# Expert tiles of a mixture-of-experts kernel: a slot's rows released at the sum, with gate and token number copied aside

## The chip, the cores and the metric

The kernel runs on one core of a Trainium2 chip. The metric is the device time of one execution in microseconds; of several executions the median is taken. A trace of one profiled execution goes with it.

## The reference

A block on x of shape (16, 256, 16, 16): x is normalised over its 256 channels and goes through an attention-weighted graph convolution, which is added to x. Then each of the 4096 tokens (256 channels) is normalised and goes through 8 experts of which the two best count, with weights from a softmax over two router logits. This second part, cut to what matters:

```python
gate_vals, gate_idx = jax.lax.top_k(x_flat @ router_w, 2)
gate_w = jax.nn.softmax(gate_vals, axis=-1)
h = gelu(einsum('nd,edf->enf', x_flat, w1) + b1[:, None, :])
out = einsum('enf,efd->end', h, w2) + b2[:, None, :]
res = x_flat[None] + out
expert_out = layernorm(res) * gamma[:, None, :] + beta[:, None, :]
y = einsum('end,ne->nd', expert_out, gates)      # then t = t + y
```

The inner width is 1024, the model width N is 256.

## The kernel before, in words

The first 375 us or so (two phases that the change does not touch) compute the convolution batch by batch, write x plus the convolution to `out` in HBM, and sort the tokens by expert: each token is written twice into a table `xbuf` in HBM, once for each of its experts, as a row of 260 floats: 256 normalised values, then its gate in column N and its token number (as an integer) in column N+1.

The last phase walks over the table in NT = 39 tiles: NPAIR = 32 full tiles of 256 rows, then 7 half tiles of 128 rows (`halves(s)` is 2 or 1). Each tile belongs to one expert. A tile's rows live in one of NB = 4 slots `xrow`, and the expert's gamma, beta and output bias, each spread to all 128 partitions, in one of four slots `gb` (384 KB of transfer). Every engine runs the same loop over steps (`tiles`, L250). In step s the tile s is in its first half, and the tile m = s - 1 in its second half. What each engine does in step s, in its order:

- SP (L343): waits until the scatter-adds of all tiles before s have landed (`s_add`, `added(s)`, L346), loads the rows of tile s+3 (L320, `load_rows`) into the slot that tile s-1 has left, then the parameter rows of tile s+3 (L326, `load_gb`). There are four tiles' loads ahead of the loop.
- PE (L552): mm1, 48 matrix products (L569) of tile s; the transposes (L542) of the rows of tile s+1, for which it waits until those rows have landed; then mm2 of tile m, 24 matrix products (L586) for each half, into banks 6 and 7.
- ACT (L698): gelu twice per chunk of tile s (L708, L709), then the high part of the split of the rows of tile s+1 (L690).
- DVE (L1095): four subtractions that make the low part of h of tile s (L1101), the low part of the split of tile s+1 (L1089); then for tile m the sum of the rows and the bias (L1109), the sum with mm2 from PSUM and its statistics for each half (L1113 to L1117), the variance (L1119), the centring with gamma (L1121); it waits for the reciprocal root (`s_mpw`), scales and adds beta (L1125), waits until the scatter-add two tiles back has landed (L1128), since it owns the same buffer `yo`, and multiplies by the gate out of `xrow` into `yo` (L1130).
- POOL (L1218): waits until the scatter-adds of all tiles before m have landed (L1223), then for the variance; takes it to the power -1/2 (L1225, here called pow); waits for `yo`, and adds its rows to `out` with an indirect transfer for each half (L1229), whose list of rows is the column of token numbers in `xrow`. Each half raises `s_add` by 16.

Two scatter-adds must not be under way at once, as a token's two rows go to the same row of `out`; L1223 sees to that. A slot of `xrow` is read to the end of its tile's scatter-add: values at L1109, gate at L1130, token numbers at L1229.

Each engine works through its own instructions in order, so a wait holds back everything behind it on that engine. SP and POOL have a DMA queue of their own each, and both run on the core's 16 DMA engines.

Of the kernel before, what the change touches and what calls it, by code (L numbers as in the profile page):

```python
# [27 lines left out]
I32 = mybir.dt.int32  # L28
U32 = mybir.dt.uint32
# [6 lines left out]
N = 256  # L36
# [40 lines left out]
def metaformer_kernel(nc, xin, pack, wall, ebc, out):  # L77
    with ExitStack() as ctx:
# [3 lines left out]
        def sem(name):  # L82
            return ctx.enter_context(nc.semaphore(name))
# [20 lines left out]
        def carve(n, dt=F32):  # L104

            at = used[0]
            used[0] += n
            assert used[0] <= WORK, used[0]
            v = work[:, at:at + n]
            return v if dt == F32 else v.bitcast(dt)  # L110
# [80 lines left out]
        mst = carve(12).rearrange("p (a s) -> p a s", a=2)  # L191
        mmv = carve(4).rearrange("p (a s) -> p a s", a=2)
        mvv, mrs = carve(2), carve(2)
        tab_c = work[:, 3 * E * N:3 * E * N + NT * 2 * E]
        tcn = work[:, 3 * E * N + NT * 2 * E:3 * E * N + NT * 2 * E + 14 * E + NT]
        tab = sb("tab", [P, 2 * NT + E], I32)
# [34 lines left out]
            sem("xT_mm"), sem("xT_hi"), sem("xT_lo"), sem("mm1"), sem("gelu"), sem("h_lo"), sem("mm2"))  # L231
        s_res, s_mvar, s_mpw, s_yo = (sem("res"), sem("res_var"), sem("res_rstd"), sem("y_rows"))
        s_add, s_zero = sem("added"), sem("padding_out")

        def steps(step_loop, step):

# [24 lines left out]
        def halves(s):  # L261

            return 1 if beyond(s, NPAIR) else 2

        def added(s):

            return 32 * NPAIR + 16 * (s - NPAIR) if beyond(s, NPAIR) else 32 * s

        def first(v, n=1):
            return isinstance(v, int) and v < n  # L270
# [11 lines left out]
        @block.sync  # L282
        def _(sp):
            xa = xin.rearrange("b (h p) n -> p b h n", p=P)
            for g in range(4):
                if g == 2:
                    sp.dma_start(cst[:], pack).then_inc(s_pack, 16)
                sp.dma_start(xall[:, 4 * g:4 * g + 4], xa[:, 4 * g:4 * g + 4]).then_inc(s_xa[g], 16)
            sp.wait_ge(s_half, POOL_SET)
            sp.dma_start(out[TOK:TOK + TILE, :].rearrange("(a p) n -> p a n", p=P), pad[:, :, 0:N]).then_inc(s_zero, 16)  # L290

            def step(f, q):
                a, f, k, d = batches(f)
                if f is not None:
                    for j in range(4):
                        if not first(f):
                            sp.wait_ge(s_wlo, 4 * f + j - 3)
                        elif j == 2:
                            sp.wait_ge(s_lh, 1)
                        sp.dma_start(stage[j], wall[bass.ds(4 * f + j, 1)].rearrange("a p c -> p (a c)")).then_inc(  # L300
                            s_wst[j], 16)
                if k is not None:
                    if not first(k):
                        sp.wait_ge(s_x1s, 16 * k)
                    sp.wait_ge(s_x1, k + 1)
                    sp.dma_start(out[bass.ds(k * N, N), :].rearrange("(h p) n -> p h n", p=P),
                                 xall[:, bass.ds(k, 1)].rearrange("p b h n -> p (b h) n")).then_inc(s_x1s, 16)

            steps(sp.Fori, step)

            sp.wait_ge(s_ncol, 1)
            for e in range(E // 2):
                pad_tile(sp, e)
            sp.wait_ge(s_tab, 1)

            def first_row(s):
                return sp.value_load(tab[0:1, bass.ds(s, 1)], min_val=0, max_val=E * CAP)

            def load_rows(row, q, w=2):
                sp.dma_start(xrow[q][:, 0:w, :],  # L320
                             xbuf[bass.ds(row, w * P), :].rearrange("(a p) c -> p a c", p=P)).then_inc(s_row[q], 16)

            def load_gb(t, j):
                e = sp.value_load(tab[0:1, bass.ds(t + NT, 1)], min_val=0, max_val=E - 1)
                rows_e = ebc.rearrange("(g e) n -> g e n", g=3)[:, bass.ds(e, 1), :].rearrange("g e n -> g (e n)")
                sp.dma_start(gb[j], rows_e.partition_broadcast(P)).then_inc(s_gb[j], 16)  # L326

            firsts = [first_row(t) for t in range(NB)]
            sp.wait_ge(s_wlo, 4 * B)
            sp.wait_ge(s_pads, 16 * E)  # L330
            sp.wait_ge(s_sc, 64 * B + 32)

            load_rows(firsts[0], 0)
            load_rows(firsts[1], 1)
            sp.wait_ge(s_x1s, 16 * B)
            load_gb(0, 0)
            load_rows(firsts[2], 2)
            load_gb(1, 1)
            load_rows(firsts[3], 3)
            load_gb(2, 2)  # L340
            load_gb(3, 3)

            def tile_step(s, m, j, u):  # L343
                if m is None or s is None or beyond(s, NT - 3):
                    return
                sp.wait_ge(s_add, added(s))  # L346
                load_rows(first_row(s + 3), (j + 3) % NB, halves(s + 3) if isinstance(s, int) else 2)
                load_gb(s + 3, (j + 3) % NB)

            tiles(sp, tile_step)  # L350
            sp.wait_ge(s_add, added(NT))
# [365 lines left out]
        def _(dve):  # L717
# [377 lines left out]
            def tile_step(s, m, j, u):  # L1095
                q, p, o = j % 2, 1 - j % 2, (j + NB - 1) % NB
                if s is not None:
                    ws = halves(s) * P
                    for h in range(FC // 2):
                        dve.wait_ge(s_g, FC // 2 * s + h + 1)  # L1100
                        tt(hlo[q][:, 2 * h:2 * h + 2, 0:ws], bank[h][:].rearrange("p (c k) -> p c k", c=2)[:, :, 0:ws],  # L1101
                           hhi[q][:, 2 * h:2 * h + 2, 0:ws], ALU.subtract).then_inc(s_lo, 1)
                    if not first(s) and not beyond(s, NT - 1):
                        split_x(p, s + 1)
                if m is not None:
                    ga, be = gb[o][:, 0, :], gb[o][:, 1, :]
                    dve.wait_ge(s_gb[o], 16 * (u + (j + NB - 1) // NB))
                    r, w = r0[p], halves(m)
                    tt(r[:, 0:w], xrow[o][:, 0:w, 0:N], gb[o][:, 2:3, :].broadcast_to([P, w, N]), ALU.add)  # L1109
                    dve.drain()  # L1110
                    for a in range(w):
                        dve.wait_ge(s_mm2, 2 * m + a + 3 - w)
                        tt(r[:, a, :], r[:, a, :], bank[6 + a][:, 0:N], ALU.add).then_inc(s_res, 2 // w)  # L1113
                        dve.drain()
                        dve.bn_stats(mst[:, a, :], r[:, a, :])
                        dve.drain()
                        dve.bn_aggr(mmv[:, a, :], mst[:, a, :])  # L1117
                    dve.drain()
                    ts(mvv[:, 0:w], mmv[:, 0:w, 1], 1e-6, None, ALU.add).then_inc(s_mvar, 1)  # L1119
                    for a in range(w):  # L1120
                        stt(r[:, a, :], r[:, a, :], mmv[:, a, 0:1], ga, ALU.subtract, ALU.mult)  # L1121
                    dve.drain()
                    dve.wait_ge(s_mpw, m + 1)
                    for a in range(w):
                        stt(r[:, a, :], r[:, a, :], mrs[:, a:a + 1], be, ALU.mult, ALU.add)  # L1125
                    dve.drain()
                    if not first(m, 2):
                        dve.wait_ge(s_add, added(m - 1))  # L1128
                    for a in range(w):
                        last = ts(yo[p][:, a, :], r[:, a, :], xrow[o][:, a, N:N + 1], None, ALU.mult)  # L1130
                    last.then_inc(s_yo, 1)

            tiles(dve, tile_step)
# [2 lines left out]
        def _(pool):  # L1136
# [81 lines left out]
            def tile_step(s, m, j, u):  # L1218
                q, p, o = j % 2, 1 - j % 2, (j + NB - 1) % NB
                if m is not None:  # L1220
                    w = halves(m)
                    if not first(m):
                        pool.wait_ge(s_add, added(m))  # L1223
                    pool.wait_ge(s_mvar, m + 1)
                    pool.tensor_tensor(mrs[:, 0:w], mvv[:, 0:w], mvh[:, 0:w], ALU.pow).then_inc(s_mpw, 1)  # L1225
                    pool.wait_ge(s_half, POOL_SET)
                    pool.wait_ge(s_yo, m + 1)
                    for a in range(w):
                        pool.indirect_dma_start(out=out, out_offset=bass.IndirectOffsetOnAxis(xrow[o][:, a, N + 1:N + 2].bitcast(U32), 0),  # L1229
                                                in_=yo[p][:, a, :], in_offset=None, compute_op=ALU.add).then_inc(s_add, 16)  # L1230

            tiles(pool, tile_step)
# [49 lines left out]
```

## Time and profile before

| | us |
|---|---|
| median of 3 runs | 808.9 |
| lowest and highest of them | 808.0 and 811.86 |
| span of the profiled execution (first to last instruction) | 808.9 |
| its own time | 810.81 |

Busy shares over the span: PE 88%, PE weight loads 75%, DVE 69%, ACT 52%, POOL 39%. The mean granted TensorE clock was 0.942 of full speed. The expert phase takes the part from about 375 us on; the half tiles begin at 727.9 us.

How to read it: a busy time is the time in which an engine had an instruction under way. A wait is put down to what ended it. The chain of waits follows back from the last instruction to whatever released each step, and so shows what the end hangs on. Times of transfers run from issue to landing, when their semaphore is raised.

### The profile page before, as it was taken

The page shows a single profiled execution, that of the slowest core. Times are in us where ns is not written, and L with a number is a line of the kernel's source. Part 1 is how long each engine was busy: PE and PEld are TensorE (multiplying, and loading weights), DVE is VectorE, ACT ScalarE, POOL GpSimd, SP SyncE. Part 2 cuts the span into 40 slices and gives each one's busy share as a digit, 9 for nine tenths or more (in the row PEclk, how much of TensorE's full clock was granted, in tenths as well). Part 3 has the DMA queues.
Part 4 walks back from the last instruction along what each step waited for, and adds up shares of the span by engine and source line. Part 5 has one row for each costly group of instructions (what it writes and reads, how often), then busy time and mean ns, then how long its engine had stood idle before and what let it go on. Part 6 is the DMA issues. An engine that isn't in the chain of part 4 may idle for free.

```text
span 808.9 us, 20331 instructions
## 1 busy us (share of the span) xinstructions
PE 709.8 (88%) x5673; PEld 603.7 (75%) x5674; DVE 556.7 (69%) x1877; ACT 417.1 (52%) x1063; POOL 314.4 (39%) x314
## 2 busy tenths in 40 slices
PE   1758999999999999822999999999999999998882
PEld 0636887877778877621899989889899989997661
DVE  6952677776777777554577777777777777776453
ACT  2414655655565655401755665555666555564460
POOL 4302245545565545642033333333333333334222
PEclk9968999999999999955999999999999999999897
DMA  9001033332233333216654454454555444544531
GB/s 330 33 28 52 23 96 119 105 104 91 91 116 125 109 97 100 93 66 192 72 62 92 93 82 84 86 81 80 89 88 82 85 85 85 76 91 89 71 67 20
DMA packets 59448, 73.42 MB, mean 91 GB/s; under 512 B 4945, under 2 KB 48977, under 8 KB 59281
## 3 DMA queue, kind: packets, MB, share of 16 engines
q1 hardware_dynamic: 44928, 53.77, 27.4%
q0 software_dynamic: 13392, 18.10, 12.7%
q10 hardware_dynamic: 1088, 1.07, 0.4%
q8 instruction: 20, 0.33, 0.2%
q14 instruction: 20, 0.16, 0.1%
HBM read 48.24 MB, written 24.68 MB: 90 GB/s over the span
## 4 chain that ended last, share of the span: by engine, by line
PE 67%; DVE 11%; issue 6%; DMA 5%; ACT 5%; POOL 2%; DVEq 2%; ACTq 0%; SPq 0%; POOLq 0%
PE bank L586 21%; PE bank L569 21%; PE bank L503 10%; PE bank L422 2%; PE bank L542 2%; DMA o<-wlo_x,work 2%; DVE work L764 2%; DMA o<-work 2%; PE bank L497 1%; PE bank L443 1%; PE bank L453 1%; PE bank L408 1%; PE bank L432 1%; DMA wlo_x<-xin 1%; ACT work L628 1%
## 5 line engine op out<-in xcount | busy, mean ns | idle before, releaser
L708 ACT ACTIVATE work<-bank,cst 128x256 bf16<-128x256 f32 (+1 forms) x312 | 156.8, 503 | 168.4 <-PE bank L569 168.4
L586 PE MATMUL bank<-whi,work 128*128 x1136 | 194.1, 278 | 4.8 <-issue 3.3
L569 PE MATMUL bank<-wlo_x,whi 128*128 128x256 bf16 (+1 forms) x1248 | 192.3, 264 | 0.1
L569 PE MATMUL bank<-wlo_x 128*128 128x256 bf16 (+1 forms) x624 | 160.7, 264 | 0.0
L586 PE MATMUL bank<-wlo_x,work 128*128 x568 | 157.6, 277 | 0.0
L709 ACT ACTIVATE bank<-bank,cst 128x256 f32<-128x256 f32 (+1 forms) x312 | 150.5, 482 | 0.0
L1101 DVE TENSOR_TENSOR work<-bank,work 128x512 bf16<-128x512 f32 (+1 forms) x156 | 96.1, 639 | 52.4 <-ACT bank L709 52.3
L586 PEld LDWEIGHTS bank<-whi,work 128*128 128x128 bf16 x1136 | 112.1, 100 | 21.5 <-issue 7.3
L569 PEld LDWEIGHTS bank<-wlo_x,whi 128*128 x1248 | 117.0, 98 | 14.2 <-issue 0.3
L1225 POOL TENSOR_TENSOR work<-work,mvh 128x2 f32<-128x2 f32 (+1 forms) x39 | 31.9, 818 | 187.7 <-DVE work L1119 172.7
L503 PE MATMUL bank<-work 128*128 128x256 f32 x384 | 92.4, 392 | 0.0
L503 PEld LDWEIGHTS bank<-work 128*128 128x128 f32 x384 | 71.6, 193 | 13.8 <-ACT work L628 4.0
L1229 POOL DMA_INDIRECT o<-wlo_x,work x36 | 56.6, 1572 | 52.3 <-DVE wlo_x L1130 44.1
L1229 POOL DMA_INDIRECT o<-work x35 | 54.9, 1569 | 49.5 <-DVE work L1130 44.7
L1184 POOL DMA_INDIRECT xbuf<-work x64 | 63.8, 996 | 22.1 <-issue 17.1
L569 PEld LDWEIGHTS bank<-wlo_x 128*128 x624 | 61.2, 98 | 6.0
L1177 POOL TENSOR_TENSOR wlo_x<-work,whi 128x512 f32 (+1 forms) x48 | 54.9, 1158 | 23.7 <-DVE work L963 20.5
L586 PEld LDWEIGHTS bank<-wlo_x,work 128*128 128x128 bf16 x568 | 56.6, 100 | 7.4
L1113 DVE TENSOR_TENSOR work<-work,bank 128x256 f32<-128x256 f32 x71 | 29.9, 421 | 32.7 <-PE bank L586 27.8
L1192 POOL TENSOR_TENSOR work<-work 128x2 f32<-128x2 f32 x16 | 11.5, 721 | 95.0 <-DVE work L931 95.0
L542 PE MATMUL bank<-cst,work 128*128 128x128 f32 x144 | 23.7, 285 | 24.9 <-DMA work<-xbuf 23.4
L1125 DVE SCALAR_TENSOR_TENSOR work<-work 128x256 f32<-128x256 f32 x71 | 31.6, 481 | 15.6 <-POOL work L1225 15.6
(199 smaller groups left out, 1169.3 us busy)
## 6 DMA issues: line engine op xcount, KB each, us to landing
work<-ebc SPq DMA_DIRECT2D x39, 384.0 KB, 6.7
work<-wall SPq DMA_DIRECT2D x48, 256.0 KB, 2.7
work<-xbuf SPq DMA_DIRECT2D x35, 260.0 KB, 2.7
wlo_x<-xin SPq DMA_DIRECT2D x4, 1024.0 KB, 11.3
cst<-wall SPq DMA_DIRECT2D x16, 256.0 KB, 3.0
o<-wlo_x SPq DMA_DIRECT2D x16, 256.0 KB, 2.2
cst<-pack SPq DMA_DIRECT2D x1, 2033.0 KB, 13.2
xbuf<-pad ACTq DMA_DIRECT2D x4, 260.0 KB, 3.8
```

Of the source, the lines that this page charges most:

```text
L503: last = pe.matmul(bank[4][:, h * N:(h + 1) * N], z[:, n % 2, h, n // 2, :], am[:, n // 2, n % 2, :], start=(n == 0), stop=(n == 2 * KC - 1))
L542: last = pe.transpose(bank[4][:, d * TILE + a * P:d * TILE + (a + 1) * P], xrow[q][:, a, d * P:(d + 1) * P], ident)
L569: last = pe.matmul(hp, wt[:, col:col + P], xt[q][:, d, 0:w], start=(n == 0), stop=(n == 5))
L586: last = pe.matmul(bank[6 + a][:, 0:N], ht[p][:, c, a * P:(a + 1) * P], wt[:, col:col + N], start=(n == 0), stop=(n == 3 * FC - 1))
L708: act.activation(hhi[q][:, c, 0:w], hp, ACT.Gelu, bias=b)
L709: last = act.activation(hp, hp, ACT.Gelu, bias=b)
L1101: tt(hlo[q][:, 2 * h:2 * h + 2, 0:ws], bank[h][:].rearrange("p (c k) -> p c k", c=2)[:, :, 0:ws], hhi[q][:, 2 * h:2 * h + 2, 0:ws], ALU.su ...
L1125: stt(r[:, a, :], r[:, a, :], mrs[:, a:a + 1], be, ALU.mult, ALU.add)
L1177: pool.tensor_tensor(wlo_f[:, at], stage[j], whi_f[:, at], ALU.subtract).then_inc(s_wlo, 1)
L1184: pool.indirect_dma_start(out=xbuf, out_offset=bass.IndirectOffsetOnAxis(idx[p][:, h, s:s + 1].bitcast(U32), 0), in_=rows[p][:, h, s, :], ...
L1225: pool.tensor_tensor(mrs[:, 0:w], mvv[:, 0:w], mvh[:, 0:w], ALU.pow).then_inc(s_mpw, 1)
L1229: pool.indirect_dma_start(out=out, out_offset=bass.IndirectOffsetOnAxis(xrow[o][:, a, N + 1:N + 2].bitcast(U32), 0), in_=yo[p][:, a, :], i ...
```

## The change

The sum L1109 stays where it is; behind it DVE copies the gate and the token number of the tile out of `xrow` into a small tile `gi` (one of two, in turn) and raises a new semaphore `s_rr`. The multiplication by the gate and the scatter-add's list read `gi`. SP waits for `s_rr` ahead of the row load, and for the scatter-adds ahead of the parameter load alone. The wait that keeps two scatter-adds apart moves from POOL, ahead of pow, to DVE, ahead of L1130; the older wait of L1128 moves up, ahead of the copies.

```diff
+        gi = [carve(4).rearrange("p (a c) -> p a c", a=2) for _ in range(2)]
...
+        s_rr = sem("xrow_read")
...
             def tile_step(s, m, j, u):
                 if m is None or s is None or beyond(s, NT - 3):
                     return
+                sp.wait_ge(s_rr, s)
+                load_rows(first_row(s + 3), (j + 3) % NB, halves(s + 3) if isinstance(s, int) else 2)
                 sp.wait_ge(s_add, added(s))
-                load_rows(first_row(s + 3), (j + 3) % NB, halves(s + 3) if isinstance(s, int) else 2)
                 load_gb(s + 3, (j + 3) % NB)
...
                     tt(r[:, 0:w], xrow[o][:, 0:w, 0:N], gb[o][:, 2:3, :].broadcast_to([P, w, N]), ALU.add)   # DVE
+                    if not first(m, 2):
+                        dve.wait_ge(s_add, added(m - 1))
+                    dve.tensor_copy(gi[p][:, 0:w, 0], xrow[o][:, 0:w, N])
+                    dve.tensor_copy(gi[p][:, 0:w, 1].bitcast(I32), xrow[o][:, 0:w, N + 1].bitcast(I32)).then_inc(s_rr, 1)
                     dve.drain()
...
-                    if not first(m, 2):
-                        dve.wait_ge(s_add, added(m - 1))
+                    if not first(m):
+                        dve.wait_ge(s_add, added(m))
                     for a in range(w):
-                        last = ts(yo[p][:, a, :], r[:, a, :], xrow[o][:, a, N:N + 1], None, ALU.mult)
+                        last = ts(yo[p][:, a, :], r[:, a, :], gi[p][:, a, 0:1], None, ALU.mult)
                     last.then_inc(s_yo, 1)
...
                     w = halves(m)               # POOL
-                    if not first(m):
-                        pool.wait_ge(s_add, added(m))
                     pool.wait_ge(s_mvar, m + 1)
...
                     for a in range(w):
-                        pool.indirect_dma_start(out=out, out_offset=bass.IndirectOffsetOnAxis(xrow[o][:, a, N + 1:N + 2].bitcast(U32), 0),
+                        pool.indirect_dma_start(out=out, out_offset=bass.IndirectOffsetOnAxis(gi[p][:, a, 1:2].bitcast(U32), 0),
```

## Rows read from the trace of the kernel before

**Rows 1.** Windows: stretch, length, busy us of PE, PEld, DVE, ACT, POOL; PEclk, DMA

```profile
650.00:700.00 50.00, 50.00 (x460) 45.00 (x459) 38.26 (x91) 28.97 (x78) 16.82 (x13) 1.00 0.45 84
728.00:765.00 37.00, 29.80 (x312) 24.27 (x310) 21.53 (x61) 18.25 (x68) 12.55 (x10) 0.88 0.49 81
765.00:808.90 43.90, 25.01 (x255) 19.98 (x253) 18.52 (x53) 13.30 (x50) 10.95 (x10) 0.81 0.30 45
```

**Rows 2.** The page's head

```profile
span 808.9 us, 20331 instructions
```

**Rows 3.** Waits from 400 to 728 us: us in total, times, longest

```profile
POOL work L1225 <- DVE work L1119: 151.5, 30, 31.5
...
DVE work L1101 <- ACT bank L709: 41.6, 60, 0.8
...
DVE work L1113 <- PE bank L586: 10.1, 30, 1.0
```

**Rows 4.** Waits from 728 to 809 us

```profile
POOL work L1225 <- DMA o<-work: 9.5, 3, 3.8
...
PE bank L542 <- DMA work<-xbuf: 7.7, 5, 2.5
...
POOL work L1225 <- DMA o<-wlo_x,work: 5.4, 2, 3.2
```

**Rows 5.** Chain that ended last, from 728 us: start us, us, what

```profile
744.70 4.83 DMA o<-work
...
750.88 0.36 DVE wlo_x L1130
...
752.04 6.69 DMA o<-wlo_x,work
...
759.47 2.17 DMA work<-xbuf
...
761.68 0.44 PE bank L542 x2
762.12 0.42 issue
...
767.00 0.68 PE bank L569 x12
...
772.52 4.47 PE bank L586 x24
...
779.94 0.36 DVE work L1130
...
781.07 5.25 DMA o<-work
...
787.56 0.36 DVE wlo_x L1130
...
788.72 4.66 DMA o<-wlo_x,work
...
795.74 3.80 DMA o<-work
...
800.79 0.36 DVE wlo_x L1130
```

**Rows 6.** Timeline of PE: first mm1 of steps 37 and 38

```profile
776.82 0.28 PE L569 MATMUL bank<-wlo_x,whi 128*128 128x128 bf16 x2
...
783.28 0.28 PE L569 MATMUL bank<-wlo_x,whi 128*128 128x128 bf16 x2
```

**Rows 7.** Groups by line on DVE, 400 to 728 us: count, busy us, mean ns

```profile
L1119 DVE TENSOR_SCALAR work<-work 128x2 f32<-128x2 f32 x30 | 5.1, 169 | 2.3
```

**Rows 8.** Timeline of SP's queue: the parameter load of tile 36

```profile
760.56 0.37 SPq L326 DMA_DIRECT2D work<-ebc  x1
```

**Rows 9.** Landing of all 39 row loads, L320

```profile
DMA to landing us min/median/max: 2.0/2.7/11.6
```

**Rows 10.** DMA issues from 377.2 to 378.3 us: a row load behind a parameter load

```profile
work<-xbuf SPq DMA_DIRECT2D x1, 260.0 KB, 7.8
```

## The prediction

> **What bounds the kernel now.** I read the windows first, to see which stretch is worth anything. While the 32 full expert tiles run, PE is busy for all of a 50 us window, at a granted clock of 1.00 [rows 1]. From 728 us on, where the seven half tiles run, PE is busy for 29.80 of 37.00 us and then for 25.01 of 43.90, at 0.88 and 0.81 [rows 1]. So a change of buffers can earn only in those last 81 us of the 808.9 us span [rows 2].
>
> The waits, cut at the same place, say why. Before 728 us POOL's pow (L1225) waited 30 times of 30 for DVE's variance and never for a scatter-add [rows 3]: the scatter-add before it had always landed, and no PE wait stands there at all. After 728 us pow waits 3 and 2 times for a scatter-add, 14.9 us together, and PE waits 5 times for a row load, 7.7 us [rows 4]. The half tiles, then, hang on two rings:
> - The row ring. A landed scatter-add of tile m lets SP load the rows of tile m+4 (SP's step m+1), PE transposes them in its step m+3 and runs mm2 of tile m+2 behind them, and that tile's scatter-add lands. One round moves the work on by two tiles.
> - The add ring. A scatter-add lands, pow runs, L1125 and L1130 make the rows, and the next scatter-add starts.
>
> The chain of waits prices both [rows 5]. I write "yo" for the start of L1130. From yo to the scatter-add's start: 781.07 - 779.94 = 1.13 us. The scatter-adds themselves took 6.69 us (tile 32), 5.25 (35), 4.66 (36) and 3.80 (37): they get shorter as the 384 KB parameter loads stop, the last of which goes with tile 35. From landing to the next yo: 781.07 + 5.25 = 786.32, yo at 787.56, so 1.24 us.
>
> Row ring, one round: landing at 758.73, row load issued 0.74 later, 2.17 to land, 0.04 to the transposes, 0.44 for them, 0.42 of issue, 4.47 for mm2, 2.95 from its end (776.99) to yo (779.94), 1.13, then 6 for the scatter-add: 18.4 us for two tiles, 9.2 each. The yos of tiles 32 and 35 lie 779.94 - 750.88 = 29.1 us apart, 9.7 a tile. The ring is the bound there, with some loss. From tile 35 on the add ring is: 1.24 + 1.13 + 4.66 = 7.0 and 1.24 + 1.13 + 3.80 = 6.2 from yo to yo.
>
> PE's own floor is far lower. In step 37 the row was there in time, and from its first mm1 to that of step 38 PE took 783.28 - 776.82 = 6.46 us [rows 6]. Of this mm1 is 4 x 0.68 = 2.7 [rows 5], transposes and issue 0.86, and mm2 the rest, 2.9. Behind a row stall mm2 took 4.47 instead: after PE had sat idle the clock was granted at its lower level, 1.2 of 2.4 GHz, for a while (0.88 and 0.81 as means).
>
> **The change, part by part.**
>
> The copies. Two tensor_copies of 128x2 a tile on DVE, behind the sum and ahead of the wait for mm2. The nearest row is L1119, 128x2, at 169 ns [rows 7]; below, a copy could cost nothing extra, above, I take L1130's 0.36 us for 128x256 [rows 5], since a strided pick of two columns can't move more than that. So 0.34 a tile, between 0 and 0.72. The cover is DVE's waiting: in 30 full tiles it waited 41.6 us for ACT's gelu and 10.1 us for mm2 [rows 3], 1.72 us a tile. Cost: nothing. If the cover were gone, it would be 39 x 0.34 = 13 us. The new wait ahead of the copies, for the scatter-add two tiles back, costs nothing: L1130 of the tile before already stood behind that landing.
>
> The moved wait. Pow no longer waits for the scatter-add; L1130 does, on DVE. What is queued behind L1130 on DVE is the next tile's h_lo and split, which ACT and PE wait for; but DVE stood at that place before too, one instruction earlier, waiting for pow. So the block ends sooner, and from landing to yo it is about 0.1 us in place of 1.24: the add ring shortens by 1.14 a link. In full tiles nothing changes, as no landing was late.
>
> The row load. SP now asks for the sum (s_rr) before the load, and for the scatter-add only before the parameter load. But SP works in order: the load for tile m+5 stands behind the wait for the landing of m and behind the parameter load of tile m+4. So a row isn't released at its sum in the half tiles, but one landing earlier than before, and its transfer runs behind 384 KB on the same queue, where until now it ran ahead of it. From landing to row issue: 0.74 + 1.09 (759.47 to 760.56) [rows 5, 8] = 1.8 us. For the load itself the bounds are 2.0 us, the shortest of L320, always at the head of its queue, and 11.6, its longest [rows 9]. I take 7.3: the start of the stage has a load with one parameter load just ahead, and it took 7.8 with 260 KB [rows 10]; a half row has 130. The Trainium skill, page "DMA: Bandwidth & Descriptors", section "Queues, rings and completion order", speaks against the change here: each DMA engine takes the descriptors of one queue's ring in their order, so a row load gets no turn until the parameter rows ahead are through. By the tail's usual 2.1 us for a load the sum below would come to -8.5 us, by ring order to -6.0; the 7.8 us row is on the rule's side.
>
> So row of m+5 landed = landing of m + 9.1, and by that way, with mm2 at 4.47: yo of m+3 = landing of m + 9.1 + 0.04 + 0.44 + 0.42 + 4.47 + 2.95 = landing + 17.4 us. The new ring moves three tiles a round.
>
> The parameter load. It follows the landing by 0.74 as before minus the row load ahead, so 1.1 earlier, never later. It starts some 0.5 us ahead of the scatter-add then, so I keep 6.7 us for a scatter-add beside it. Below, the chain's 5.25 beside an older one; above, 8.8, one row load of 2.1 more.
>
> **The sum, yo by yo.** Tile 31's last scatter-add now shares the engines with a row load more, and starts 0.3 earlier: landed at 750.5 (749.53 before; bounds 749.2 and 751.6). Yo 32 at 750.6. Yo 33 by the add ring: 750.6 + 0.1 + 1.13 + 6.7 = 758.5. Yo 34: add ring 766.4, row ring 750.5 + 17.4 = 767.9, so 767.9. Yo 35: row 37 is there at 758.4 + 9.1 = 767.5, no stall; add ring with 5.5 (the parameter load by then 2 us ahead): 774.6. Yo 36: row 38 at 766.3 + 9.1 = 775.4, a stall of 1 us, 775.4 + 8.3 = 783.7. Yo 37: add ring 783.7 + 1.23 + 4.66 = 789.6, PE 789.8. Yo 38: 789.8 + 1.23 + 3.80 = 794.8. It was at 800.79 [rows 5], and what follows is untouched: -6.0 us. About half of it is given back in tiles 33 to 36 and the rest in the last two links.
>
> The profiled execution had 808.9 us as its span and 810.81 as its own time, which becomes 804.8. The median of the three runs shown is 808.9, so the execution is a usual one, 0.2% above; on the median I predict 802.9 us. A measurement of this kernel can tell about 0.5%, 4 us, from no change (the three runs spread over 3.9).
>
> **The rivals.**
>
> Rows come quickly. If the load slips in between the parameter packets and needs some 3 us, the row ring is gone and the add ring alone sets the half tiles: 750.6, 758.5, 766.4, 774.3, then 780.8 (5.25), 787.3 (PE's 6.46) and 792.3: -8.5 in all, 800.4 us. For it speaks that the queue is idle half the time; against it the 7.8 [rows 10]. With every scatter-add at 5.25 beside the loads yo 38 comes at 788 to 789: -12, 797 us, the low end.
>
> Only the add ring gains. If the load behind the parameter rows takes the 11.6 of the start, yo of m+3 is landing + 21.7, and with 7.8 from yo to landing a round is 29.5 for three tiles, 9.8 each, no better than the 9.7 of now. Then only the last three links give back 1.14 each: -3.4 us, 805.5, inside what counts as no change. For it: the engines there also carry the scatter-adds. Against it: that 11.6 had more than one load ahead.
>
> Slower. DVE becomes the bound of the full tiles. The place is the stretch from L1109 to L1113; it decides from 1.72 us a tile on for copies, wait and semaphore together, where h_lo comes late, and with it PE. At 2.1 us it would cost 32 x 0.4 = 12.8, less the 6 gained: 815.7 us. For it: DVE is the next busiest engine there, 38.26 of 50 us [rows 1]. Against it: two copies would have to cost six times the 0.34.
>
> That the change doesn't do what it says is half in my forecast: rows are held by SP's order, not by their sum.
>
> **How the numbers follow.** The forecast has 57 in 100, fast rows 17, the add ring alone 21, DVE as the bound 5. The range runs from 797 (fast rows with short scatter-adds) to 808 (the add ring alone, with the spread of the runs on top), and leaves out the slower case and some outliers, 2 in 10. Faster by over 0.5% means under 804.9: nearly all of the forecast (53), all of the fast rows, and a few of the add ring alone: 0.73. Within 0.5%: 0.22. Slower: 0.05.
>
> **What would show it.** Right: PE's row waits after 728 us fall from five to one or two; pow waits for no scatter-add, and L1130 does, four times or more; the row loads' median rises from 2.7 us to above 5; yo to yo is 7 to 8.5 us in tiles 33 to 36; the windows before 728 us stay as they are. Wrong: a PE wait or a clock below 1.00 in the full tiles (DVE's cost), row loads near 2.7 us (then it is faster than I say) or near 11 (then there is little).

## The result, and the profile after

The changed kernel took 803.54 us in the median of 20 runs, the kernel before 811.62: a ratio of 0.990, 95% interval 0.988 to 0.992. The forecast was 6.0 us less, 0.74%. The medians lie 8.1 us apart, 6.4 to 9.7 by the interval, a little more than the forecast. The span of the profiled execution went from 808.9 [rows 2] to 802.8 us, 6.1 less. What follows is read from this one pair of traces; they do not show where the other 2 us of the medians went.

The windows of the changed kernel, with the columns of [rows 1]:

```profile
650.00:700.00 50.00, 50.00 (x461) 44.99 (x459) 38.98 (x101) 28.38 (x76) 16.95 (x13) 1.00 0.56 80
...
728.00:765.00 37.00, 32.82 (x351) 26.37 (x350) 23.27 (x74) 18.63 (x70) 12.55 (x10) 0.95 0.47 75
765.00:802.80 37.80, 21.66 (x223) 16.58 (x219) 17.58 (x59) 12.81 (x49) 11.44 (x10) 0.88 0.30 52
```

The full tiles are what they were, PE busy throughout: from the yo of tile 5 to that of tile 30 it took 272.96 us before and takes 272.96 now. In the half tiles PE is busy for more of a shorter stretch, at a higher granted clock. The waits from 728 to 805 us, against [rows 4]:

```profile
POOL work L1230 <- DVE work L1126: 15.9, 7, 4.1
...
DVE wlo_x L1137 <- DMA o<-work: 7.7, 4, 3.5
...
DVE work L1137 <- DMA o<-wlo_x,work: 5.4, 2, 2.9
...
PE bank L545 <- DMA work<-xbuf: 2.4, 3, 1.4
```

Pow (now L1230) waits 7 times of 7 for DVE's variance. The wait for the scatter-add stands on L1137, the multiplication by the gate, six times and 13.1 us; the row waits on PE went from five and 7.7 us to three and 2.4. The chain that ended last, from 728 us, against [rows 5]:

```profile
744.51 6.20 DMA o<-work
...
750.74 0.37 DVE wlo_x L1137
...
751.90 7.16 DMA o<-wlo_x,work
...
759.09 0.37 DVE work L1137
...
760.22 7.38 DMA o<-work
...
769.47 5.74 DMA work<-xbuf
...
779.03 4.07 PE bank L572 x48
...
790.68 3.92 DMA o<-work
794.60 0.02 issue
794.62 0.36 DVE wlo_x L1137
```

From a landing to the next yo it is now 0.02 to 0.03 us (794.60 to 794.62; before 1.24). The exception is yo 37, 0.76 us behind its landing; the chain reaches it through the row load of 769.47 and PE. But the scatter-adds beside parameter loads became longer: 7.16 and 7.38 us where 6.69 and 6.06 had been. The yos, one by one:

| tile | before | predicted | changed |
|---|---|---|---|
| 32 | 750.88 | 750.6 | 750.74 |
| 33 | 760.49 | 758.5 | 759.09 |
| 34 | 769.96 | 767.9 | 767.62 |
| 35 | 779.94 | 774.6 | 775.97 |
| 36 | 787.56 | 783.7 | 783.77 |
| 37 | 794.62 | 789.8 | 789.55 |
| 38 | 800.79 | 794.8 | 794.62 |

The ends agree; the steps between don't quite: predicted were links of 7.9, 9.4, 6.7, 9.1, 6.1 and 5.0 us, measured 8.4, 8.5, 8.4, 7.8, 5.8 and 5.1.

The row loads, in the list of DMA issues (count, size of one, median us to landing):

```profile
work<-xbuf SPq DMA_DIRECT2D x35, 260.0 KB, 6.1
```

The copies, in DVE's timeline of a full tile:

```profile
726.32 0.68 DVE L1112 TENSOR_TENSOR work<-work 128x512 f32<-128x512 f32 x1
726.91 0.16 DVE L1115 COPY work<-work 128x2 f32<-128x2 f32 x1
726.99 0.16 DVE L1116 COPY work<-work 128x2 int32<-128x2 int32 x1
727.32 0.42 DVE L1120 TENSOR_TENSOR work<-work,bank 128x256 f32<-128x256 f32 x1 [0.17 <-issue]
```

and the waits of the full tiles, against [rows 3]:

```profile
DVE work L1104 <- ACT bank L712: 40.6, 60, 0.8
...
DVE work L1120 <- PE bank L589: 2.3, 6, 1.4
```

From the sum to the first addition of mm2 it is 1.00 us now, 0.83 in a tile of the kernel before: the copies cost 0.17 a tile. They came out of the wait for mm2, which fell from 10.1 to 2.3 us in 30 tiles.

### The profile page after: what moved, and what is told of

Read it like the earlier page. It is cut to its first block, busy times and chain, and to the rows that moved or that the text cites. A ratio compares the mean times of both kernels' runs of the same rounds, so it can differ in the third digit from the quotient of the medians.

```text
span 802.8 us, 20399 instructions
## 1 busy us (share of the span) xinstructions
PE 708.5 (88%) x5673; PEld 601.3 (75%) x5674; DVE 561.4 (70%) x1955; ACT 416.9 (52%) x1063; POOL 315.4 (39%) x314
## 4 chain that ended last, share of the span: by engine, by line
PE 70%; DVE 10%; issue 6%; DMA 5%; ACT 4%; DVEq 2%; POOL 2%; SPq 0%; ACTq 0%; POOLq 0%
PE bank L572 22%; PE bank L589 22%; PE bank L506 11%; PE bank L425 2%; DMA o<-work 2%; PE bank L545 2%; DVE work L767 2%; PE bank L500 1%; PE bank L446 1%; PE bank L456 1%; PE bank L411 1%; PE bank L435 1%; DMA work<-xbuf 1%; DMA wlo_x<-xin 1%; ACT work L631 1%
## 5 line engine op out<-in xcount | busy, mean ns | idle before, releaser
L572 PE MATMUL bank<-wlo_x,whi 128*128 128x256 bf16 (+1 forms) x1248 | 195.3, 264 | 1.1 <-DVE wlo_x L1092 0.9
L589 PE MATMUL bank<-whi,work 128*128 x1136 | 189.9, 274 | 5.5 <-issue 4.8
L572 PE MATMUL bank<-wlo_x 128*128 128x256 bf16 (+1 forms) x624 | 162.6, 264 | 0.0
L589 PE MATMUL bank<-wlo_x,work 128*128 x568 | 155.6, 274 | 0.0
L572 PEld LDWEIGHTS bank<-wlo_x,whi 128*128 x1248 | 115.0, 98 | 18.5 <-issue 2.3
L1230 POOL TENSOR_TENSOR work<-work,mvh 128x2 f32<-128x2 f32 (+1 forms) x39 | 33.5, 860 | 166.1 <-DVE work L1126 166.1
L506 PE MATMUL bank<-work 128*128 128x256 f32 x384 | 94.1, 397 | 0.0
L1191 POOL DMA_INDIRECT xbuf<-work x64 | 63.7, 995 | 22.1 <-issue 17.1
L604 ACT ACTIVATE work<-wlo_x,work 128x256 f32 (+1 forms) x56 | 29.8, 589 | 20.7 <-DVE work L760 18.7
```

The source lines that it names most:

```text
L506: last = pe.matmul(bank[4][:, h * N:(h + 1) * N], z[:, n % 2, h, n // 2, :], am[:, n // 2, n % 2, :], start=(n == 0), stop=(n == 2 * KC - 1))
L572: last = pe.matmul(hp, wt[:, col:col + P], xt[q][:, d, 0:w], start=(n == 0), stop=(n == 5))
L589: last = pe.matmul(bank[6 + a][:, 0:N], ht[p][:, c, a * P:(a + 1) * P], wt[:, col:col + N], start=(n == 0), stop=(n == 3 * FC - 1))
L1191: pool.indirect_dma_start(out=xbuf, out_offset=bass.IndirectOffsetOnAxis(idx[p][:, h, s:s + 1].bitcast(U32), 0), in_=rows[p][:, h, s, :], ...
```

## The experiments

Beside the ratio of whole runs I use the stretch from the yo of tile 30 to that of tile 38 in each trace, which leaves the drift of the earlier phases out. It was 69.2 us before (one trace), 62.5 in the changed kernel's first trace, 63.1 and 63.7 in the traces of its two repeats as a control; so a difference of 1 us in it says little.

| kernel | yo 30 to yo 38, us | ratio to before, 95% interval |
|---|---|---|
| the wait moved, rows as before | 68.7 | 0.9985, 0.995 to 1.002 |
| rows early, the wait as before | 66.0 | 0.993, 0.990 to 0.997 |
| row load ahead of parameter load, twice | 61.7, 61.8 | 0.989, 0.985 to 0.993; 0.991, 0.988 to 0.994 |
| parameters of tiles 35 to 38 early | 58.9 | 0.985, 0.981 to 0.990 |
| the same, in steps 28 to 31 | 64.7 | 1.0005, 0.997 to 1.004 |
| the same, one in four steps | 59.6 | 0.988, 0.984 to 0.992 |
| 12 more copies a tile | 63.7 | 0.987, 0.983 to 0.992 |
| 36 more copies a tile | 65.4 | 1.022, 1.017 to 1.028 |
| the changed kernel again, twice | 63.1, 63.7 | 0.989, 0.985 to 0.993; 0.991, 0.988 to 0.993 |

**The wait alone.** The kernel before, with

```diff
-                    if not first(m, 2):
-                        dve.wait_ge(s_add, added(m - 1))
+                    if not first(m):
+                        dve.wait_ge(s_add, added(m))
...
-                    if not first(m):
-                        pool.wait_ge(s_add, added(m))
                     pool.wait_ge(s_mvar, m + 1)
```

> The kernel before with one part of the change alone: the wait that keeps two scatter-adds apart stands on DVE ahead of L1130 and no longer on POOL ahead of pow; rows are released at the scatter-add as before. Two rings (my theory): the row ring stays the bound up to tile 35, so PE still waits for a row load five times and the yos of tiles 32 to 35 stay some 9.5 us apart; only the last three links shorten by 1.14 us: 3.4 us less, a ratio of 0.996. Rival, the wait alone did it: 6 us less or more, 0.990, with few row waits. Rival, the rows alone did it: 1.000.

The time stayed, and the row waits with it (waits from 730 to 811 us):

```profile
PE bank L542 <- DMA work<-xbuf: 8.2, 4, 2.9
```

The last three links took 18.7 us together (20.9 before), but from yo 30 to yo 35 it took 50.0 us where it had been 48.4: the earlier tiles gained nothing. What held them comes out of the next run. The wait alone is worth little.

**The rows alone.** The changed kernel, with

```diff
-                    if not first(m):
-                        dve.wait_ge(s_add, added(m))
...
+                    if not first(m):
+                        pool.wait_ge(s_add, added(m))
                     pool.wait_ge(s_mvar, m + 1)
```

> The changed kernel with one part undone: pow waits on POOL for the scatter-add before, as it did; rows are released at the sum, gate and token number are copied aside. Two rings: PE's row waits go, but the add ring has its 1.24 us from landing to yo back, and with scatter-adds of 7.2 us a link is 1.24 + 1.13 + 7.2 = 9.6 us in tiles 33 to 36, as slow as the row ring was: a ratio of 1.000, between 0.997 and 1.002. Rival, the rows alone did it: 0.990.

Here my theory missed: 0.993, and 3.2 us of the stretch. By whole runs, this can't be told from the whole change (0.990 to 0.997 against 0.988 to 0.992); by the traces it can, 66.0 us against 62.5 to 63.7. The chain says where the 9.6 us a link went:

```profile
751.13 6.57 DMA o<-wlo_x,work
757.78 0.59 POOL work L1230
...
760.08 6.14 DMA o<-work
...
768.62 5.94 DMA o<-wlo_x,work
...
776.93 5.50 DMA o<-work
...
784.83 3.81 DMA o<-wlo_x,work
```

The scatter-adds start later after a landing and take less, and land as far apart as in the changed kernel: 757.70, 766.22, 774.56 and 782.43, so 8.5, 8.3 and 7.9 us, against 8.5, 8.4 and 7.8 there (landings at 759.06 and 767.60; the next two by the yos they released, 775.97 and 783.77). Both parts of a link shift against each other, and its length is that of something else which starts at the landing: the parameter load. It is issued some 0.7 us after the landing and takes 6.5 to 6.8, and the scatter-add beside it lands 0.7 to 1.4 us after it. SP's queue in this run, and the list of issues from 749 to 776 us:

```profile
758.43 0.37 SPq L328 DMA_DIRECT2D work<-ebc  x1
...
work<-ebc SPq DMA_DIRECT2D x4, 384.0 KB, 6.6
```

What pow costs ahead of the scatter-add is hidden behind that. So the moved wait gains only in the links before tile 33 and in the last two, 3.5 us in all by these two traces, which with the 3.2 of this run makes the 6.7 of the change.

The kernel before has the same ring, with the row load in it as well. SP's queue and POOL there:

```profile
751.36 0.37 SPq L326 DMA_DIRECT2D work<-ebc  x1
...
769.51 0.37 SPq L326 DMA_DIRECT2D work<-ebc  x1
...
771.11 1.58 POOL L1229 DMA_INDIRECT o<-wlo_x,work  x1 [1.75 <-DVE wlo_x L1130]
```

The parameter load goes out 1.83 us after the landing (749.53 to 751.36, 758.73 to 760.56 [rows 8]), behind the row load, and takes 6.4 to 6.7. The scatter-adds of tiles 32, 33 and 34 start 0.68, 1.06 and 1.60 us after its issue, and land 0.68, 0.73 and 0.72 us after it has landed, so 9.20, 8.95 and 8.93 us behind the landing before. PE's row waits, and the slow mm2 behind them, delayed the later two of these starts and not the landings; only tile 35, whose yo came 3.3 us after a landing, was late by them. In the run with the wait alone the same holds: tile 34's scatter-add starts at 773.09, 0.09 us ahead of the parameter load, and still lands 0.69 after it.

So "rows early" changes two things: rows come sooner, and the parameter load goes out 1.1 us sooner after a landing, as the row load no longer stands ahead of it. From landing to landing, tiles 32 to 34 gained 0.2, 0.4 and 0.6 us here, and tile 35, where the row wait had counted, 1.8. No run turns the order round and leaves the release of the rows as it was, so how the 3.2 us divide between the two is not shown.

**The row load ahead of the parameter load.** The changed kernel, with SP's step

```diff
...
-                sp.wait_ge(s_add, added(s))
-                load_gb(s + 3, (j + 3) % NB)
...
+                if not first(s, 2) and not beyond(s, NT - 2):
+                    sp.wait_ge(s_add, added(s - 1))
+                    load_gb(s + 2, (j + 2) % NB)
```

> The changed kernel with SP's order turned round: in step s the row load of tile s+3 waits for the sum alone, and the parameter load of tile s+2 comes behind it, after the landing of tile s-2 as now. So a row load no longer stands behind a parameter load. If ring order is what makes the row load take 6.1 us at the median, it falls to below 3, and PE's last row waits go. Add ring as the bound (my theory of the changed kernel): yo to yo in tiles 33 to 36 stays 1.23 us plus the scatter-add, which loses a row load from its side and goes from about 7.2 to 6.7: some 2 us less than the changed kernel, ratio to before 0.987. Rival, the row load is the bound of the changed kernel: 4 us less or more, 0.985 or below. Rival, the parameter load alone sets the scatter-add's length: as the changed kernel, 0.990.

```profile
work<-xbuf SPq DMA_DIRECT2D x35, 260.0 KB, 2.7
...
work<-xbuf SPq DMA_DIRECT2D x4, 130.0 KB, 5.2
```

In the full tiles the median row load is back at 2.7 us; in the half tiles the load before its own is still under way, but PE waits for no row any more. The stretch is 0.8 us shorter than the first trace of the changed kernel and 2 below the last. The scatter-adds beside parameter loads did not shorten as expected: they took 7.2, 7.6, 6.9 and 6.7 us, as in the changed kernel, though the last two had no row load beside them any more. So the second rival came true, that the parameter load alone sets their length. A repeat was made beside a control:

> The kernel with the row load ahead of the parameter load, once more beside the control. Its trace had 61.7 us from yo of tile 30 to yo of tile 38, 0.8 to 1.4 below the changed kernel, with no row wait left on PE. If the row load behind the parameter load costs the changed kernel no more than that, the two agree within 0.2%. Rival, the row load is its bound: 0.5% below the control.

0.991 against 0.991. So the row load behind the parameter load was not what bound the changed kernel as a whole; at the resolution of whole runs it cost nothing. The one link that it set is the last but one, 5.8 us in its first trace (5.4 in the others) and 5.1 here.

**Parameter rows early.** The kernel of the last experiment, with places of their own for the parameter rows of tiles 35 to 38, loaded from ACT in its first four steps:

```diff
+                if first(s, 4):
+                    k = act.value_load(tab[0:1, 2 * NT - 4 + s:2 * NT - 3 + s], min_val=0, max_val=E - 1)
...
+                    act.dma_start(gbh[s], rows_k.partition_broadcast(P)).then_inc(s_gbh, 16)
...
+                    g = gbh[m - NT + 4] if beyond(m, NT - 4) else gb[o]
```

> The order of the run before this one, and the parameter rows of the last four tiles (35 to 38) have places of their own and are loaded from ACT's queue during the first four tiles, so that no parameter load runs beside the scatter-adds of tiles 32 to 38. If the scatter-adds beside parameter loads are the bound of the changed kernel, they fall from about 7 us to 3.9, a link of the add ring to 5.1, and PE's 6.46 us a step becomes the bound: yo of tile 38 about 750.7 + 5 x 6.5 + 5.1 = 788, a span of 796, ratio 0.982. Rival, the length of a scatter-add there has nothing to do with the parameter load: 0.987 to 0.990.

The scatter-adds of tiles 32 to 38 fell to 3.8 and 3.9 us at the median (issues from 753 to 800 us):

```profile
o<-wlo_x,work POOLq DMA_INDIRECT x4, 3.8
o<-work POOLq DMA_INDIRECT x3, 3.9
```

So the parameter load was what made them long. The stretch is 3.6 us shorter than in the changed kernel, not 6.6 (the ratio, 0.985, has an interval that overlaps the changed kernel's): the links are 5.5, 7.3, 7.7, 7.5, 7.7 and 5.0 us, and PE is their bound, at a floor that I had taken too low. Its chain:

```profile
767.84 2.78 PE bank L594 x24
...
770.63 4.04 PE bank L577 x48
...
775.33 2.79 PE bank L594 x24
...
778.20 4.12 PE bank L577 x48
```

mm1 (L577) takes 4.0 to 4.2 us here, and the windows give 1.00 as the granted clock for the whole of it. The start of the phase lost time: PE was busy for 8.80 of the 10 us from 410 on, with the DMA engines busy for a share of 0.91 (10.00 and 0.53 in the changed kernel), and the yo of tile 30 came at 734.9 (732.1, and 731.7 and 730.1 in its repeats). The early loads are the likely cause of PE's 1.2 us; no run shows it.

**The same loads, late.** On SP's queue, one in each of steps 28 to 31:

```diff
+                if beyond(s, NPAIR - NB) and not beyond(s, NPAIR):
+                    load_gb(s + 7, gbh[s - NPAIR + NB], s_gbh)
```

> As the run with early parameter rows, but the four loads for tiles 35 to 38 go out on SP's queue, one in each of the steps 28 to 31 (the last four full steps are written out for it), so that the start of the expert phase stays free of them. From yo of tile 30 to yo of tile 38 the early-parameter run took 58.9 us, the changed kernel 62.5: here 58.9 again, and nothing lost at the start: a span near 799, ratio to before 0.986. The new bound is PE: in that run 7.5 to 7.7 us a half tile at full clock, not the 6.46 of my prediction. Rival, the loads in steps 28 to 31 hold up scatter-adds or rows of the full tiles: PE waits before tile 32 and 0.990 or more.

The rival came true. The waits from 690 to 765 us:

```profile
DVE wlo_x L1149 <- DMA o<-work: 10.6, 3, 5.7
DVE work L1149 <- DMA o<-wlo_x,work: 9.7, 2, 5.3
...
PE bank L580 <- DVE wlo_x L1100: 6.7, 3, 4.6
```

Two parameter loads a tile make the scatter-adds of the full tiles 27 to 30 8.1 to 11.6 us long. DVE stands at the multiplication by the gate (L1149) for them, 20.3 us, and PE waits behind it for the split of the next tile's rows (L1100). All that the half tiles gained is lost there: 1.0005.

**The same loads, spread.** One in every fourth step, from step 7 to step 19:

```diff
+            def hold(i):
+                e = sp.value_load(tab[0:1, bass.ds(i + NT + NT - 5, 1)], min_val=0, max_val=E - 1)
...
+                sp.dma_start(held[:, bass.ds((i - 1) * (3 * N), 3 * N)], rows_e.partition_broadcast(P)).then_inc(s_gbh, 16)
```

> As the two runs with early parameter rows, but the four loads for tiles 35 to 38 are spread out, one in every fourth step from step 7 to step 19, on SP's queue, into a place in the constants that the expert phase leaves free. Neither the start nor the last full tiles have more to carry. If the parameter loads beside the scatter-adds are what bounds the half tiles of the changed kernel, yo of tile 30 to yo of tile 38 takes 59 us here (62.5 and 63.1 in the changed kernel's two traces), PE keeps 50.00 of 50 us before tile 32, and the whole is some 3.5 us below the changed kernel: ratio to before 0.985, 0.004 below the control. Rival, even one such load in four steps holds up the full tiles as in steps 28 to 31: no better than the control.

The stretch is 59.6 us, as expected, and the full tiles from 410 us on stay at PE's floor. The ratio, 0.988, lies 0.002 below the control's, and their intervals overlap: a version better than the change as a whole is not shown. Its trace lost time at the start, where no such load runs yet; the timeline of PE:

```profile
398.81 0.39 PE L604 MATMUL bank<-whi,work 128*128 x2 [3.39 <-issue]
```

At the same place the changed kernel's traces have 1.55, 2.33 and 1.09 us; what held PE there the profile doesn't show.

**The cover of the copies.** The changed kernel with 12, then 36 more copies a tile, whose results nothing reads:

```diff
+                    for c in range(36):
+                        dve.tensor_copy(dup[:, 0:w, c], xrow[o][:, 0:w, N])
```

> The changed kernel with twelve more copies of a gate column a tile, into places that nothing reads. In the changed kernel's trace a copy of 128x2 follows its neighbour after 0.075 us, so they take 0.9 us a tile. DVE still waited 40.6 us for ACT and 2.3 for PE in 30 full tiles, 1.43 us a tile. If that waiting is the cover, nothing shows: the full tiles keep PE at 50.00 of 50 us, the time is that of the changed kernel within 0.5%. Rival, DVE has no such cover: 0.9 x 32 = 29 us more.

> The changed kernel with 36 more such copies: 2.7 us a tile, 1.27 beyond the cover of 1.43. DVE becomes the bound of the full tiles: 32 x 1.27 = 41 us more than the changed kernel, about 843 us, and PE waits in every full tile. Rival, the copies run beside other work without limit: no change.

Twelve: 0.987, as the control's 0.989, and DVE's waits for ACT in the full tiles are nearly half used up:

```profile
DVE work L1105 <- ACT bank L713: 23.5, 33, 0.8
```

Thirty-six: 833.9 us, 30 more than with twelve, where 39 had been expected. Their trace, the timeline of a full tile and the waits of PE from 400 to 750 us:

```profile
601.53 2.60 DVE L1117 COPY work<-work 128x2 f32<-128x2 f32 x36
```

```profile
PE bank L573 <- DVE wlo_x L1093: 13.8, 25, 0.6
```

36 copies take 2.51 us (601.53 to 604.04), 0.07 each. From yo 5 to yo 30 it took 291.08 us here and 272.96 with twelve: 0.72 more in each of 25 tiles. So 1.8 was covered, and with the 0.17 of the change itself the cover is some 2.0 us a tile. The waits had given 1.72 before, and after the change 1.43, which makes 1.60 with the 0.17: both a little low. 32 x 0.72 makes 23 of the 30 us; the other 7 lie mostly ahead of tile 5, and their cause is not shown.

## Why the prediction was right where it was, and where it was not

The copies cost nothing: right, and for the reason given. They took 0.17 us a tile, half of the 0.34 put down, the full tiles didn't move (50.00 of 50 us), and the two runs with more copies put the cover at 2.0 us a tile.

Two parts, of which neither alone gives the gain: right in its result, by the traces. Rows alone gave 3.2 us of the stretch, the wait alone 0.5, which is within its spread, both together 5.5 to 6.7. Whole runs give 0.7% and 1.0% for rows alone and both, with intervals that overlap, and nothing that can be measured for the wait.

The row ring as the bound of the kernel before: wrong for tiles 32 to 34. The 9.2 us a tile that the prediction adds up for it fit the links, but their landings followed the parameter load, by 0.7 us each time; PE's row waits lengthened the link to tile 35 alone. That the parameter load would go out 1.1 us earlier is in the prediction, and right; that this by itself shortens the links is not in it.

The row isn't released at its sum but one landing earlier, and runs behind the parameter load: right. The median load rose from 2.7 to 6.1 us, and it fell back to 2.7 when SP's order was turned round. PE's row waits fell from five to three, not to one or two. The ring order that the Trainium skill states ("DMA: Bandwidth & Descriptors", section "Queues, rings and completion order") fits these two runs.

What the row load then does was mis-sized: 7.3 us was put down, 5.7 to 6.1 measured in the half tiles, and mm2 behind it, put down at 4.47, took 2.8 to 2.9 at a granted clock of 1.00 in all of them but one. So yos 34 and 36 were not set by the row ring, as I had it, but by the add ring; the links are even and not in turn long and short. Yo 37 it did set, as forecast. The turned order, at 0.991 against 0.991 for its control, shows that this ring had little left to give.

The scatter-add beside a parameter load was mis-sized the other way: 6.7, then 5.5 and 5.25 us, and 7.2 to 7.4, then 6.8 and 6.6 measured. The step that failed is the sentence that the moved wait shortens the add ring by 1.14 us a link. It does so in the links without a parameter load. Beside one, a scatter-add that starts 0.9 to 1.2 us earlier takes 0.6 to 1.2 us longer, as the run with the rows alone shows, and the ring is landing, parameter load, next landing: some 8.4 us in tiles 33 to 35, whatever stands in between. The two errors of size cancel over tiles 33 to 36, and that is luck: the sum of 6.0 us was met in the spans (6.1) with the parts set otherwise.

The rival in which the rows come quickly and yield 8.5 us had the same fault, and a floor of 6.46 us for PE that holds only where the mm2 before was slow. The rival on DVE did not come, and its point of decision, 1.72 us, was a little low against the 2.0 measured.

## What to carry to other kernels

Where two transfers start at the same event, ask which of them sets the end, and what the ring waits for; to start the other one earlier here only made it longer. Look at the order of two loads on one queue, too: the second goes out later by the time that it takes to issue the first, 1.1 us here. Read a stage's floor from several steps in a row that run without a stall: one good step behind a bad one flatters the engine. And before a wait is moved to another engine, look at what is queued behind it there: DVE's wait for the scatter-add cost nothing as long as the add landed in time, and held up PE as soon as it did not.

## What the runs showed of the hardware

48 matmuls of 128 columns with a weight load each (mm1 of a half tile) took 2.84 us in steps 36 and 37 of the kernel before, and 4.0 to 4.2 in steps 34 to 38 of the run with early parameter rows, both at a granted clock of 1.00: 59 and 84 to 88 ns each. What goes with it in the traces of the kernel before, of the changed kernel and of that run is the mm2 ahead of it: where that took 3.9 to 5.4 us (a full tile's, or one at a lower granted clock) mm1 took 2.8 to 3.3, and where it took 2.8 to 2.9 mm1 took 4.0 to 4.2, whether PE had just waited or not. It is no rule: in the run with the late loads mm1 took 4.1 us behind a full tile's mm2, too. The Trainium skill, page "TensorE: Matmul & The Clock Gate", section "Back-to-back issue gap", gives some 81 ns for a sustained stream of such pairs, which is close to the longer time. That weights or instructions had been taken in ahead during the slow mm2, and made the shorter one possible, is an idea; no run here shows it.

A scatter-add of 128 rows of 1 KB took 3.6 to 4.2 us in tiles 36 to 38 with no parameter load under way (4.7 once, in the kernel before). Beside one of 384 KB it took 6.6 to 7.8 in the changed kernel and its repeats, where it starts 0.4 to 0.8 us behind the issue of that load, and 5.3 to 6.7 in the kernel before, where it starts 0.7 to 2.6 us behind. The two halves of a full tile beside two such loads took 8.1 to 11.6 each.
